# Audio tower layer: retrieval with 64-row queries and scores in array halves, feature-major result, position phase added on VectorE

**Profiler page.** One profiled execution on the slowest core, in us unless ns is written; L12 is line 12 of the kernel. 1 busy time (PEld: TensorE's weight loads), 2 busy tenths in 40 slices (PEclk: granted clock), 3 DMA queues, 4 the chain that ended last, 5 costly groups with the idle time before them and its releaser, 6 DMA issues. The chain is left out here.

```text
span 475.5 us, 7385 instructions
## 1 busy us (share of the span) xinstructions
PE 409.1 (86%) x2254; PEld 291.8 (61%) x2254; DVE 319.3 (67%) x671; ACT 259.8 (55%) x438; POOL 123.5 (26%) x136
## 2 busy tenths in 40 slices
PE   3991039999999549999999999969999999999993
PEld 0571025868676437988998898856456456456441
DVE  0239967584848686578677669756778778777631
ACT  3667726474749383334324334126786786786761
POOL 0000042435363443332233335310220220220100
PEclk9997559999999758999999999986999999999998
DMA  1140000000000000000000000000000000000010
GB/s 37 45 202 1 0 1 1 0 0 0 0 1 1 1 1 1 1 1 1 0 0 0 0 0 1 0 2 0 1 22 13 10 23 11 13 22 11 12 24 21
DMA packets 8514, 5.72 MB, mean 12 GB/s; under 512 B 8081, under 2 KB 8209, under 8 KB 8361
## 3 DMA queue, kind: packets, MB, share of 16 engines
q1 hardware_dynamic: 8488, 5.41, 3.8%
HBM read 3.37 MB, written 2.04 MB: 11 GB/s over the span
## 5 line engine op out<-in xcount | busy, mean ns | idle before, releaser
L1003 ACT ACTIVATE sm<-at_f 125x250 f32<-125x250 f32 x32 | 12.1, 379 | 65.8 <-PE at_d L1078 65.7
L953 POOL TENSOR_TENSOR turned<-ua,vb 128x250 f32<-128x250 f32 x32 | 22.9, 716 | 84.2 <-DVE vb L1167 84.2
L1415 ACT ACTIVATE h<-A,main 128x500 f32<-128x500 f32 x56 | 35.0, 676 | 6.3 <-PE A L1455 6.3
L1384 POOL TENSOR_TENSOR cen<-cen,main 125x8 f32<-125x8 f32 x16 | 26.5, 1668 | 43.6 <-DVE cen L1369 43.6
L775 POOL TENSOR_TENSOR rstd<-var,main 125x8 f32<-125x8 f32 x8 | 13.0, 1643 | 90.9 <-DVE var L695 90.9
L1182 DVE TENSOR_TENSOR sm<-at_d,main 125x500 f32<-125x500 f32 x32 | 21.6, 676 | 16.1 <-PE at_d L1078 16.0
L527 PE MATMUL in<-main,xn 125*128 125x125 f32 x32 | 5.8, 311 | 29.8 <-DVE xn L704 29.8
L1166 DVE TENSOR_TENSOR ua<-cs,at_ab 128x500 f32<-128x500 f32 x32 | 21.5, 672 | 14.3 <-PE at_ab L1052 14.1
L1672 DVE TENSOR_TENSOR zg<-zr,G 128x500 f32<-128x500 f32 x32 | 21.5, 672 | 13.7 <-ACT zr L1568 11.5
L1463 PE MATMUL A<-h,main 128*64 128x500 f32 x128 | 30.0, 589 | 0.0
L1454 PE MATMUL A<-xsplit,w_high 128*128 128x500 f32 x64 | 27.5, 429 | 0.0
(11 more groups left out here) (293 smaller groups left out, 1185.2 us busy)
## 6 DMA issues: line engine op xcount, KB each, us to landing
main<-main_pack SPq DMA_DIRECT2D x1, 2565.5 KB, 9.6
tower_out<-y SPq DMA_DIRECT2D x8, 125.0 KB
tower_out<-y SPq DMA_DIRECT2D x8, 124.0 KB
win<-windows SPq DMA_DIRECT2D x4, 148.4 KB
tok<-tok_pack SPq DMA_DIRECT2D x1, 129.0 KB, 2.1
```

Of the source, the lines that this page charges most:

```text
L953: g(x[:, 0, :], y[:, 0, :], z[:, 0, :], ALU.subtract)
L1384: nc.gpsimd.tensor_tensor(N.rstd[u % 2][:, :], N.var[u % 2][:, :], w("minus_half", HP), ALU.pow)\
L1415: x = nc.scalar.activation(dst[:, :], src, ACT.Relu, bias=bias)
```

**Old kernel.**

- time, median of 3 runs: 473.36 us (471.98 to 476.78)
- profiled execution, its own time: 477.56 us
- span of the profiled execution: 475.5 us
- TensorE busy: 409.1 us (86%)
- VectorE busy: 319.3 us (67%)
- ScalarE busy: 259.8 us (55%)
- GpSimd busy: 123.5 us (26%)

**Computes.**

```python
mem1_cos = jnp.cumsum(pos_cos[None, :, :, None] * content[:, :, None, :], axis=1)
mem1_sin = jnp.cumsum(pos_sin[None, :, :, None] * content[:, :, None, :], axis=1)
...
off_ph = center[:, :, :, None, :] + deltas[..., None] * 0.1
oc, os_ = (jnp.cos(off_ph), jnp.sin(off_ph))
qc = (pce * oc - pse * os_).reshape(B, L, H * Wn, P)
qs = (pse * oc + pce * os_).reshape(B, L, H * Wn, P)
retrieved = (jnp.einsum('blpd,blhp->blhd', mem1_cos, qc) + jnp.einsum('blpd,blhp->blhd', mem1_sin, qs)) / sqrtP
...
kv_cos = jnp.cumsum(sc[..., None] * gv, axis=1)
kv_sin = jnp.cumsum(ss[..., None] * gv, axis=1)
gate_cum = jnp.clip(jnp.cumsum(gate, axis=1), 1.0, None)
kv_ret = (kv_cos * key_cos[..., None] + kv_sin * key_sin[..., None]).sum(axis=2)
kv_ret = kv_ret / (jnp.sqrt(gate_cum) * sqrtP)
combined = mh_out + kv_ret
mu = combined.mean(-1, keepdims=True)
var = combined.var(-1, keepdims=True)
lnx = (combined - mu) / jnp.sqrt(var + 1e-05) * ln_g + ln_b
```

**Change tried.**

- Position phase: the position's phase is added to the centre's phase on VectorE ahead of the sine and cosine (`add`). ScalarE then does four absolute-value passes and two sine passes of 1000 columns per unit (`trigA`, `trigB`, `trigC`). The queries have 64 rows, not 128, and the product with `tabB` is gone; ScalarE copies the queries (`qd`).
- Two batches (`q` = 0 and 1) stand in the two halves of the array in the query, score and weighing products. `select` has 64 columns per product.
- Weighing: the content and value rows are the stationary operand, the masked scores move, in 250 and 125 columns. Both memories accumulate into one bank, with features on the partitions, and ScalarE copies the result (`cb`). The factor of the gate's root is broadcast by TensorE (`rb`) and multiplied into one operand of the scores by VectorE (`rq`).
- The order of the retrieval is a fixed plan (`AT_PLAN`) without loops, started after the window weights of all units are turned.
- Expert stage: the output projection takes the feature-major result directly and the norm's factor is applied after it; the variance is a product with a column of 1/64 (`var`). The first expert layer uses float32 products of 64 rows in two array halves in place of two split products of 128 rows, so the splits (`split`, `xsplit`) and their set-up go. The second bias product goes. `PLAN` and `EARLY` are new.

Before the retrieval, one table of sines is left out of the set-up and one scaled table of positions is added.

```diff
+AT_PLAN = [
+    ("turn10", 0), ("tw10", 0), ("trigA", 2), ("turn11", 0), ("tw11", 0), ("sc0", 1), ("qry1", 1), ("off1", 0),
+    ("kq", 1), ("rb", 2), ("sc1", 1), ("turn00", 1), ("spr11", 2), ("tw00", 1), ("spr10", 2), ("trigB", 2),
+    ("qd0", 1), ("wg0", 1), ("trigC", 2), ("ks", 2), ("qry0", 2), ("mask01", 0), ("mask00", 0), ("turn01", 1),
+    ("cb", 0), ("wg1", 1), ("spr00", 3), ("off0", 1), ("rq", 1), ("add", 3), ("mask11", 0), ("spr01", 3),
+    ("mask10", 0), ("tw01", 1), ("qd1", 1),
+]
+REST_AFTER = {"vector": ((0, "turn11"), (3, "mask10"), (4, "mask10")), "scalar": ((1, "qd1"),),
+              "tensor": ((2, "sc1"), (4, "wg1")), "gpsimd": ((3, "tw11"), (4, "tw11"))}
...
+        def gpsimd(pool, name, u):
+            g = nc.gpsimd.tensor_tensor
+            if name[0:2] == "tw":
+                a, q = int(name[2]), int(name[3])
+                p = 2 * u + a
+                pool.wait_ge(turn_of[q], p + 1)
+                wait(pool, o_psum, p - 1)
+                x, y, z = turned[2 * a + q], ua[q], vb[q]
+                g(x[:, 0, :], y[:, 0, :], z[:, 0, :], ALU.subtract)
+                g(x[:, 1, :], y[:, 1, :], z[:, 1, :], ALU.add).then_inc(mix_of[q], 1)
+        def scalar(act, name, u):
+            f = nc.scalar.activation
+            k = u % 2
+            if name[0:4] == "trig":
+                t, c = features(cen_of(u), LP), cs[k]
+                both = c[:, :, 0, :], c[:, :, 1, :]
+                if name == "trigA":
+                    act.wait_ge(added, u + 1)
+                    for q in two:
+                        wait(act, turn_of[q], 2 * (u - 1))
+                    f(both[0], t, ACT.Abs).then_inc(trig_step, 1)
+                    f(both[1], t, ACT.Abs, bias=w("minus_half", 128, 0, 1)).then_inc(trig_step, 1)
+                elif name == "trigB":
+                    for n, x in enumerate(both):
+                        act.wait_ge(trig_step, 4 * u + n + 1)
+                        f(x, x, ACT.Abs, bias=w("minus_one")).then_inc(trig_step, 1)
+                else:
+                    for n, x in enumerate(both):
+                        act.wait_ge(trig_step, 4 * u + n + 3)
+                        f(x, x, ACT.Sin, bias=w("half_pi"), scale=-PI_BELOW).then_inc(cs_ready, 1)
+            elif name == "ks":
+                act.wait_ge(ku_ready, u + 1)
+                for x in (kk[k], qq[k]):
+                    y = f(x[:, :], x[:, :], ACT.Sin, bias=w("posP", a=2, b=3), scale=w("posP", a=1, b=2))
+                y.then_inc(ks_ready, 1)
+            elif name[0:2] == "qd":
+                a = int(name[2])
+                p = 2 * u + a
+                act.wait_ge(o_psum, p + 1)
+                wait(act, s_psum, p - 1)
+                f(qd[a][:, :], psO[:, a * LP:a * LP + LP], ACT.Copy).then_inc(qd_ready, 1)
+            elif name[0:3] == "off":
+                a = int(name[3])
+                p = 2 * u + a
+                act.wait_ge(s_psum, p + 1)
+                wait(act, pv_psum, p - 1)
+                x = sm[a][:, :].rearrange("p (q j b c) -> p q j b c", q=2, b=3, c=HP)
+                y = psF[0:HP, :].rearrange("p (q f) -> p q f", q=2)[:, :, 0:2 * HP].rearrange("p q (j c) -> p q j c", c=HP)
+                f(x[:, :, :, 1, :], y, ACT.Copy).then_inc(smf_ready, 1)
+            elif name == "cb":
+                act.wait_ge(pv_psum, 2 * u + 2)
+                f(cont[:, u * 512:u * 512 + QF], psP[:, 0:QF], ACT.Copy).then_inc(comb_ready, 1)
+        mm = nc.tensor.matmul
+        def tensor(pe, name, u):
+            k = u % 2
+            if name == "rb":
+                pe.wait_ge(root_ready, 1)
+                wait_ab(pe, 0, name, u)
+                for half in two:
+                    for a in two:
+                        for q in two:
+                            t, c = u * QT + 4 * half + 2 * a + q, a * LP + half * HP
+                            x = mm(AB[0][64 * q:64 * q + 64, c:c + HP], root[:, t:t + 1].broadcast_to([HP, 64]),
+                                   w("ident", HP, 0, HP), start=True, stop=True)
+                x.then_inc(rb_psum, 1)
+            elif name[0:3] == "spr":
+                a, q = int(name[3]), int(name[4])
+                pe.wait_ge(mt_done, u // 2 + 1)
+                wait_ab(pe, q, name, u)
+                for part in two:
+                    x = mm(AB[q][:, part * LP:part * LP + LP], heads[:, 4 * part + 2 * a + q, :].bitcast(F32R),
+                           mT[:, u * LP:u * LP + LP].bitcast(F32R), start=True, stop=True)
+                x.then_inc(ab_psum_of[q], 1)
+            elif name[0:3] == "qry":
+                a = int(name[3])
+                p = 2 * u + a
+                for q in two:
+                    pe.wait_ge(mix_of[q], p + 1)
+                wait(pe, qd_ready, p - 1)
+                for part in two:
+                    for q in two:
+                        x = mm(psO[64 * q:64 * q + 64, a * LP:a * LP + LP], w("select", a=64 * part, b=64 * part + 64),
+                               turned[2 * a + q][:, part, :], start=part == 0, stop=part == 1)
+                x.then_inc(o_psum, 1)
+            elif name[0:2] == "sc":
+                a = int(name[2])
+                p = 2 * u + a
+                pe.wait_ge(qd_ready, p + 1)
+                pe.wait_ge(rq_ready, u + 1)
+                wait(pe, smd_ready, 2 * p)
+                wait(pe, smf_ready, p)
+                for j in two:
+                    for m, l in ((0, 0), (0, 1), (1, 1)):
+                        for q in two:
+                            r, c = slice(64 * q, 64 * q + 64), a * LP
+                            keys, x = (s["tabA"], qd[a][r, :]) if j == 0 else (kk[k][:, c:c + LP], qq[k][r, c:c + LP])
+                            b, o = (D[q], (2 * j + m) * HP) if m == l else (psF, q * 512 + j * HP)
+                            x = mm(b[0:HP, o:o + HP], keys[r, m * HP:m * HP + HP], x[:, l * HP:l * HP + HP],
+                                   start=True, stop=True)
+                x.then_inc(s_psum, 1)
+            elif name[0:2] == "wg":
+                a = int(name[2])
+                p = 2 * u + a
+                pe.wait_ge(smd_ready, 2 * p + 2)
+                pe.wait_ge(smf_ready, p + 1)
+                if a == 0:
+                    wait(pe, comb_ready, u)
+                for j, rows in enumerate((cont, val)):
+                    for m in two:
+                        for q in two:
+                            src = u * 512 + (4 * m + 2 * a + q) * 64
+                            c = (6 * q + 3 * j + 2 * m) * HP
+                            o = a * LP + m * HP
+                            x = mm(psP[64 * q:64 * q + 64, o:a * LP + LP], rows[0:HP, src:src + 64],
+                                   sm[a][:, c:c + (1 if m else 2) * HP], start=j == 0 and m == 0, stop=j == 1 and m == 1)
+                x.then_inc(pv_psum, 1)
+        v = nc.vector
+        def vector(dve, name, u):
+            k = u % 2
+            if name == "add":
+                c = features(cen_of(u), LP)
+                v.tensor_tensor(c, c, row_of(s["pos"][:, :], 4), ALU.add).then_inc(added, 1)
+            elif name == "kq":
+                wait(dve, s_psum, 2 * (u - 1))
+                for x, src in ((kk[k], sto), (qq[k], key)):
+                    p = src[:, u * QF:(u + 1) * QF]
+                    y = v.scalar_tensor_tensor(out=x[:, :], in0=p, scalar=w("posP", b=1), in1=p,
+                                               op0=ALU.mult, op1=ALU.max)
+                y.then_inc(ku_ready, 1)
+            elif name == "rq":
+                dve.wait_ge(rb_psum, u + 1)
+                dve.wait_ge(ks_ready, u + 1)
+                v.tensor_tensor(qq[k][:, :], qq[k][:, :], AB[0][:, 0:QF], ALU.mult).then_inc(rq_ready, 1)
+            elif name[0:4] == "turn":
+                a, q = int(name[4]), int(name[5])
+                p = 2 * u + a
+                dve.wait_ge(ab_psum_of[q], p + 1)
+                dve.wait_ge(cs_ready, 2 * (u + 1))
+                wait(dve, mix_of[q], p)
+                c = cs[k][:, q * 2 + a, :, :]
+                v.tensor_tensor(ua[q][:, :, :], c, row_of(AB[q][:, 0:LP], 2), ALU.mult)
+                v.tensor_tensor(vb[q][:, :, :], c[:, 1::-1, :], row_of(AB[q][:, LP:2 * LP], 2), ALU.mult)\
+                    .then_inc(turn_of[q], 1)
+            elif name[0:4] == "mask":
+                a, q = int(name[4]), int(name[5])
+                p = 2 * u + a
+                dve.wait_ge(s_psum, p + 1)
+                wait(dve, pv_psum, p - 1)
+                x = sm[a][:, 6 * q * HP:6 * (q + 1) * HP].rearrange("p (j b c) -> p j b c", b=3, c=HP)
+                tri = w("mask", HP, 0, HP).rearrange("p (a b c) -> p a b c", a=1, b=1).broadcast_to([HP, 2, 2, HP])
+                v.tensor_tensor(x[:, :, 0:3:2, :], D[q][0:HP, 0:4 * HP].rearrange("p (j m c) -> p j m c", m=2, c=HP),
+                                tri, ALU.mult).then_inc(smd_ready, 1)
```

(131 more changed lines are left out.)

366 lines of the change are left out of this document (118 added, 248 removed), and 9 rows, old and new, of the table PLAN.

**Estimate beforehand.** The prediction took TensorE to bound the retrieval before, with three engines near each other after. It summed 473 - 33 (retrieval units) + 7 (fill) + 3 (start of experts) = 450 us, range 435 to 465.

**After the run.** Run time went down by 6.8%.

The changed kernel takes 441.13 us (median of 4 runs, 438.88 to 443.46) against 472.67 us (471.16 to 476.78) for the kernel before: a ratio of 0.932, with a 95% interval of 0.9233 to 0.9408. It is faster.

A forecast was written before the change was run, and what follows sets the result against it.

The forecast's parts named there:

- products of two batches side by side: Retrieval: products in two array halves run side by side, halving query and weighing; scores gain less if weight loads bind.
- the retrieval with its fill: Retrieval and its first turns: 33 us less from shorter units, about 7 us given back by the fill.
- the start of the experts: Start of the expert stage: 5.13 us of set-up idle go, work done ahead is lost; 3 us lost at clock 0.74.
- TensorE sets the pace of the retrieval: Retrieval before the change: TensorE busy 59.58 of 60 us, a unit of four batches about 16.3 us.
- The forecast's unit: Retrieval after the change: 12.2 us per unit, so 8 x 4.1 = 33 us less.
- seventeen passes of 0.67 us: VectorE in a retrieval unit: work worth seventeen passes of 500 columns, about 11.4 us.
- three engines came near each other: Retrieval unit: TensorE 10 to 12 us, VectorE about 11.4, ScalarE about 10, hence 12.2 us expected.
- The bracket for the scores: Score products on TensorE: 2.6 to 5.2 us per unit, gaining less if weight loads bind.
- The fill: Start of the retrieval: first turns wait for six ScalarE passes behind the set-up, giving back about 7 us.
- The experts' rhythm: Expert stage: stays TensorE-bound, nearly unchanged per unit; transposes and second bias product go, variance products come.

**Why the prediction was right in its sum, and where its steps missed.**

The forecast was 450 us, between 435 and 465, and faster; 441.13 us was measured. The retrieval got shorter by the step that the forecast named, products of two batches side by side. Two of its terms were mis-sized, with opposite signs: the retrieval with its fill gained 45.1 us in the profiles, not 26, and the start of the experts lost 12.8 us, not 3. That the sum came within 9 us of the measured time is in part luck.

- **What bounded the kernel before.** The forecast said that TensorE sets the pace of the retrieval, with 16.3 us per unit of four batches. That holds: it was busy 32.67 of 33 us there, and a unit took 16.8 us in the middle of the retrieval (16.4 over all seven steps from the first to the last).

```profile
202.00:235.00 33.00, 32.67 (x240) 29.69 (x239) 23.57 (x40) 11.34 (x19) 11.12 (x16) 1.00 0.00 1
```

- **The main cause.** The forecast said that query, score and weighing products of two batches would run side by side in the two halves of the array and take TensorE out of the way. That is shown, and it is the main cause of the 31.5 us. With products that cannot stand side by side, and all else of the change kept (one batch's scores took the other's operands), the unit took 18.70 us and the kernel 509.15 us, slower than the kernel before; in the changed kernel the unit takes 10.83 us. (Query, weighing and root products were widened for this, so the 18.70 us may be too many; the sum of the products by themselves, an estimate, is 16.9, still not less than the 16.8 us before. About 5 of the 509.15 us lie ahead of the retrieval and have another cause.) Only putting the halves' products in another order cost 22 us (463.33 us). So the dropped passes, the 64-row queries and the moving scores would by this have gained about nothing without it: TensorE, full before, was full again. What they are worth beside it was not tested.
- **The unit, mis-sized.** The forecast had 12.2 us per unit and 33 us less in all; the unit took 10.83 us, and the retrieval from its first product with a cosine to its last copy took 51.8 us less (143.5 to 91.7 us in the profiles). The unit fell by 5.9 us, which eight times is about 47 of these; the rest lies in the last steps, which take 9.99, 7.20 and 8.31 us after. The forecast's unit holds two errors in one term. VectorE's work was counted as seventeen passes of 0.67 us, 11.4 us; but consecutive passes start 0.585 us apart, as the end of one overlaps the next, and seventeen at this spacing are 9.9 us; three passes that took longer beside GpSimd's work (the one over `key` 1.19 us, not 0.73) make it 10.83. (The trace before has this spacing too: two such passes start at 203.00 and 203.58 us.) Then 0.8 us were added because three engines came near each other; but VectorE ran without a gap (22.00 of 22 us busy) and hardly waited for the others. Freed of 0.85 us by leaving out most of the position pass, the unit fell by 0.84 us. The bracket for the scores, 2.6 to 5.2 us per unit, allowed for weight loads that bind; they took 3.0 us.
- **The fill.** The forecast gave back 7 us, as the first turns wait for six ScalarE passes behind the set-up. From the block's start to the first product with a cosine it took 6.7 us more.
- **The start of the experts, mis-sized.** The forecast counted 3 us lost; from the last copy to the gates' transposes of unit 0 it took 25.8 us, not 13.0, so 12.8 us were lost. The step that failed is the view of this stretch as one set-up wait saved and one short chain added. After the change unit 0's chain starts behind the retrieval, and the output projections of units 1 and 2 and a variance take turns in one shared bank with it, at a granted clock of 0.61: the eight instructions of a projection take 2.07 us there and 1.14 us at full clock. Moving unit 0's chain ahead brought its transposes 10 us sooner and the time not at all (440.04 us); moving its logits ahead of the other units' projections as well brought the logits 9 us sooner and the gates 2 us (438.52 us, not to be told from 441.13). Why the loss is 12.8 us is told by this in part only: it is a queue of dependent steps over the shared bank and VectorE's order, which order would shorten it was not found, and what the low clock takes of it was not told apart.
- **The experts' rhythm.** The forecast said nearly unchanged. From one unit's transposes of gates to the next it takes 18.48 us after (310.92 to 329.40) and 17.93 before (349.45 to 367.38), but the last two such steps after are shorter, 16.4 us each (before 17.9 and 16.9), so the stage from the gates of unit 0 to the end takes 144.2 us against 144.4.
- **Outside the forecast.** 5.9 us of the difference of the two profiled spans lie ahead of the retrieval, in code that is the same, and are not of the change: with one and the same code up to that point the stretch took 158.6 us in the changed kernel and 163.8 in the run whose products could not stand side by side.

**What to carry to other kernels.**

Where TensorE is full with products that use only half of its rows or columns, count what it would take with two of them side by side before anything else, and then add up the passes of the next engine: that sum, with the spacing of consecutive passes read from a timeline and not the duration of one, and with the passes that are longer beside another engine, was the new pace here. And count what the next stage had done ahead in the shadow of the old one: work that is no longer done ahead is paid at the next stage's start, here at a granted clock of 0.61.

**What was not expected of the hardware.**

- TensorE begins a product in a free half ahead of products that come earlier in the program and wait for the other half. With the loop over the halves outermost, the second half's first product began at 210.32 us, while three later products of the first half, ahead of it in the program, began at 210.53, 210.75 and 210.85 us. The Trainium skill, "TensorE: Matmul & The Clock Gate", section "The mechanism", has matmuls start and end strictly in the order of the program; this trace differs, by the start times of its records.
- VectorE passes that work on two tensors in SBUF took longer beside GpSimd's additions. The pass over `key` took 0.73 us while GpSimd was idle (170.74 us) and 1.19 us beside it, and GpSimd's own addition of 250 columns took 1.15 us instead of 0.72 at those times (194.99 and 195.60 us). A pass with one operand in PSUM took its 0.66 us beside GpSimd too (214.63 us).
- In the token stage four products of the same form took 3.70 us up to the stage's end in the profile before (19.35 and 26.68 us) and 1.94 us from 18.81 us on in the profile after, with the same code. The retrieval's block began at 164.5 us in the profile before, and at 163.8 us in the run whose products could not stand side by side, which shows 3.70 us as well; it began at 158.6 us in the profile after. The granted clock of the stretch from 0 to 40 us reads 1.00 in the profile before, and 0.95 after, so that column does not show it; the length of the products does.
